# Last attention of the second layer: exponentials split in rows and turned by DMA, in place of TensorE transposes

### What does this kernel compute?

```python
def gat_layer(x, graph, W, b):            # x: 8 x 1024 x features
    h = x @ W
    s = jnp.einsum('bnd,bmd->bnm', h, h) * graph
    s = jnp.where(s == 0.0, NEG_INF, s)
    a = jax.nn.softmax(s, axis=2)
    return jnp.einsum('bnm,bmd->bnd', a, h) + b
heads = jax.vmap(lambda W, b: gat_layer(flow_x, graph, W, b))(Wh, bh)
...
x = jax.nn.leaky_relu(cat, negative_slope=0.01)
out = gat_layer(x, graph, W_out, b_out)   # the last attention, 64 features
return jax.nn.leaky_relu(out, negative_slope=0.01)
```

### What was edited?

PE's f32 transposes and the two PSUM tiles `psE` go. ACT writes the f16 high part from the row tile (`Hn`), POOL the low part (`Ln`), and SP issues two transposing DMAs a tile; four row buffers of each are used in turn. The copy of the attention's product to `OT` moves from ACT to DVE, `HP` holds all batches, and the order of the work behind a batch follows that of the heads. DVE keeps the mask, the bias, `split`, `repeat`, `normalise` and `finish`; POOL keeps the add into X.

```diff
-        psE = [m.ps(f"psE{i}", [P, HALF]) for i in range(2)]
+        Hn = m.sb("Hn", [P, RING, N], F16)
+        Ln = m.sb("Ln", [P, RING, N], F16)
 ...
+            @block.sync
+            def _(sp):
+                def turn(b, t, first=False):
+                    g, half, r = NT * b + t, t // 4, t % 4
+                    if r == 0 and not first:
+                        sp.wait_ge(S["o_ps"], 2 * b + half - 1)
+                        apart(sp, c)
+                    sp.wait_ge(S["hi"], g + 1)
+                    apart(sp, c)
+                    sp.dma_start_transpose(EH[half][:, :, cols(r)], Hn[:, r, :]).then_inc(hi_turned[r], 16)
+                    sp.wait_ge(S["lo"], g + 1)
+                    apart(sp, c)
+                    sp.dma_start_transpose(EL[half][:, :, cols(r)], Ln[:, r, :]).then_inc(lo_turned[r], 16)
 ...
+                def low(b, t, first=False):                      # POOL
+                    pool.wait_ge(S["hi"], g + 1)
+                    if not first or half:
+                        pool.wait_ge(lo_turned[r], 16 * (2 * b + half))
+                    pool.tensor_tensor(out=Ln[:, r, :], in0=Z[:, r, :], in1=Hn[:, r, :], op=ALU.subtract)\
+                        .then_inc(S["lo"], 1)
 ...
-                            for j in range(4):                   # PE
-                                end = pe.transpose(psE[k][:, cols(j)], Z[:, t % 4, cols(4 * k + j)], ident[:, :])
 ...
-                        act.activation(EH[half][:, 4 * k:4 * k + 4, cols(t % 4)],
-                                       psE[k][:, :].rearrange("p (j n) -> p j n", n=P), ACT.Copy).then_inc(S["hi"], 1)
+                    act.activation(Hn[:, r, :], Z[:, r, :], ACT.Copy).then_inc(S["hi"], 1)
 ...
-                        dve.tensor_tensor(out=EL[half][:, 4 * k:4 * k + 4, cols(t % 4)],
-                                          in0=psE[k][:, :].rearrange("p (j n) -> p j n", n=P),
-                                          in1=EH[half][:, 4 * k:4 * k + 4, cols(t % 4)],
-                                          op=ALU.subtract).then_inc(S["lo"], 1)
+                def copy_output(i, early=False):                 # DVE, was ACT
+                    dve.tensor_copy(OT[:, :], psA[:, :]).then_inc(S["ot"], 1)
```

More of the change, by code:

```diff
@@ L1722, in _ @@
                 dve.wait_ge(step, 8)
-        HP = [m.sb(f"HP{q}", [P, NT, 2 * D], F16) for q in range(2)]
+        RING = 4
+        HP = m.sb("HP", [P, NT, B, 2 * D], F16)
         XG = [m.sb(f"XG{q}", [P, N], F16) for q in range(2)]
@@ L1727, in l1_output @@
         XB = [m.sb(f"XB{q}", [P, N], F16) for q in range(2)]
-        mx = m.sb("mx", [P, 4])
-        nb = m.sb("nb", [P, 4])
+        mx = m.sb("mx", [P, RING])
+        nb = m.sb("nb", [P, RING])
         rs = [m.sb(f"rs{q}", [P, NT]) for q in range(2)]
         rinv = m.sb("rinv", [P, 4])
+        Hn = m.sb("Hn", [P, RING, N], F16)
+        Ln = m.sb("Ln", [P, RING, N], F16)
         EH = [m.sb(f"EH{k}", [P, NT, HALF], F16) for k in range(2)]
@@ L1736, in l1_output, with ahead @@
         psS = [m.ps(f"psS{i}", [P, N]) for i in range(2)]
-        psE = [m.ps(f"psE{i}", [P, HALF]) for i in range(2)]
         psA = m.ps("psA", [P, HALF])
         psB = m.ps("psB", [P, HALF])
-        psB16 = psB[:, :].bitcast(F16)
+        psX16 = m.ps("psX", [P, N], F16)
         S = {k: m.sem(k) for k in (
-            "h_hi", "h_lo", "xt_ps", "xt", "xg", "scores", "masked", "bias", "exps", "transposed", "hi", "lo",
+            "h_hi", "h_lo", "xt_ps", "xt", "xg", "scores", "masked", "bias", "exps", "hi", "lo",
             "o_ps", "ot", "on_ps", "rinv", "o1", "o2", "o3", "x")}
+        hi_turned = [m.sem(f"hi_turned{r}") for r in range(RING)]
+        lo_turned = [m.sem(f"lo_turned{r}") for r in range(RING)]
+        def ahead(b, q, t, last):
+            return (b, q, t + 2) if t < NT - 2 else None if last else (b + 1, 1 - q, t - NT + 2)
         def phases(eng, unit):
@@ L1753, in l1_output, with unit @@
         with nc.Block() as block:
+            @block.sync
[11 more added lines that the diff above has]
+                    sp.dma_start_transpose(EL[half][:, :, cols(r)], Ln[:, r, :]).then_inc(lo_turned[r], 16)
+                def unit(b, q, first=False, last=False):
+                    for t in range(NT):
+                        turn(b, t, first)
+                phases(sp, unit)
             @block.gpsimd
             def _(pool):
+                def low(b, t, first=False):
+                    g, half, r = NT * b + t, t // 4, t % 4
+                    pool.wait_ge(S["hi"], g + 1)
[3 more added lines that the diff above has]
+                        .then_inc(S["lo"], 1)
                 def add_x(i, b, half):
@@ L1762, in unit @@
                 def unit(b, q, first=False, last=False):
-                    if not first:
-                        add_x(2 * b - 2, b - 1, 0)
-                        add_x(2 * b - 1, b - 1, 1)
+                    for t in range(NT):
+                        low(b, t, first)
+                        if t == 3 and not first:
+                            add_x(2 * b - 2, b - 1, 0)
+                        if t == 7 and not first:
+                            add_x(2 * b - 1, b - 1, 1)
                 pool.sem_inc(S["x"], FREE)
@@ L1773, in _, with turn @@
             def _(pe):
-                def turn(b, q):
+                def turn(b):
                     pe.wait_ge(S["h_lo"], b + 1)
                     for t in range(NT):
-                        last = pe.transpose(psB16[:, cols(t)], HP[q][:, t, :], c["ident16"][:, :])
+                        last = pe.transpose(psX16[:, cols(t)], HP[:, t, b, :], c["ident16"][:, :])
                     last.then_inc(S["xt_ps"], 1)
@@ L1785, in scores, with turned, attend, turn_output @@
                     last.then_inc(S["scores"], 1)
-                def attend(q, half, j0):
+                def turned(b, half, early=False):
+                    if not early:
+                        pe.wait_ge(S["ot"], 2 * b + half)
+                    for r in range(RING):
+                        pe.wait_ge(hi_turned[r], 16 * (2 * b + half + 1))
+                        pe.wait_ge(lo_turned[r], 16 * (2 * b + half + 1))
+                def attend(b, half, j0):
                     for j in range(j0, j0 + 4):
-                        pe.matmul(psA[:, :], HP[q][:, j, :], EH[half][:, j, :], start=(j == 0), stop=False)
-                        last = pe.matmul(psA[:, :], HP[q][:, j, :], EL[half][:, j, :], start=False, stop=(j == NT - 1))
+                        pe.matmul(psA[:, :], HP[:, j, b, :], EH[half][:, j, :], start=(j == 0), stop=False)
+                        last = pe.matmul(psA[:, :], HP[:, j, b, :], EL[half][:, j, :], start=False, stop=(j == NT - 1))
                     if j0:
                         last.then_inc(S["o_ps"], 1)
-                def turn_output(i):
+                def turn_output(i, early=False):
                     pe.wait_ge(S["ot"], i + 1)
+                    if not early:
+                        pe.wait_ge(S["o1"], i)
                     for t in range(4):
@@ L1799, in turn_output, with behind @@
                     last.then_inc(S["on_ps"], 1)
+                def behind(b, t, early=False):
+                    if t == 1:
+                        turn_output(2 * b - 2, early)
+                    if t == 2:
+                        turned(b - 1, 1)
+                        attend(b - 1, 1, 0)
+                    if t == 3:
+                        attend(b - 1, 1, 4)
+                    if t == 5:
+                        turn_output(2 * b - 1)
                 def unit(b, q, first=False, last=False):
@@ L1802, in unit @@
                     for t in range(NT):
[L1803 to L1807, removed]
+                        new = ahead(b, q, t, last)
+                        if new:
                             if t == NT - 2:
+                                pe.wait_ge(S["xg"], b + 2)
                                 pe.wait_ge(S["xt"], 4 * b + 8)
-                            pe.wait_ge(S["masked"], g + 1)
-                            scores(1 - q, t - NT + 2)
@@ L1812, in unit @@
[L1812 to L1815, removed]
-                            for j in range(4):
-                                end = pe.transpose(psE[k][:, cols(j)], Z[:, t % 4, cols(4 * k + j)], ident[:, :])
-                            end.then_inc(S["transposed"], 1)
-                        if not first:
[L1820 to L1837, removed]
+                            pe.wait_ge(S["masked"], NT * b + t + 1)
@@ L1838, in unit @@
+                            scores(new[1], new[2])
+                        if not first:
+                            behind(b, t)
+                        if t == 1 and not last:
+                            turn(b + 1)
                         if t == 6:
-                            attend(q, 0, 4)
+                            turned(b, 0, first)
+                            attend(b, 0, 0)
                         if t == 7:
```

(98 more changed lines are left out.)

### What does the profiler show before the change?

The page is one execution under the profiler, slowest core; times in us unless marked ns, Lnnn a source line. Parts: engine busy times, 40 slices in busy tenths (PEclk is TensorE's granted clock), DMA queues, the critical chain, the costliest instruction groups (busy, mean ns, idle before and its releaser), DMA issues. The chain is left out here.

```text
span 3138.6 us, 55707 instructions
## 1 busy us (share of the span) xinstructions
PE 2562.4 (82%) x14130; PEld 1266.1 (40%) x14130; DVE 2494.1 (79%) x4175; ACT 2306.8 (73%) x3003; POOL 2029.7 (65%) x1120
## 2 busy tenths in 40 slices
PE   6856666666848999999999999999996887695785
PEld 4411111111434555555555555555553554353231
DVE  5689999999677888888888888888885898434895
ACT  1578888888548888888888888888885776221664
POOL 2379999999637777777777777777774001101786
PEclk9989999999959999999999999999998999796898
DMA  6187787878329999999999999999996000001000
GB/s 197 43 197 210 210 209 207 209 207 211 91 37 181 182 183 184 183 183 183 184 183 183 184 183 182 182 184 183 183 184 113 1 0 1 29 1 45 7 4 27
DMA packets 1147508, 435.36 MB, mean 139 GB/s; under 512 B 1106608, under 2 KB 1109808, under 8 KB 1146288
## 3 DMA queue, kind: packets, MB, share of 16 engines
q1 hardware_dynamic: 1147440, 434.52, 65.4%
HBM read 155.43 MB, written 6.29 MB: 52 GB/s over the span
## 5 line engine op out<-in xcount | busy, mean ns | idle before, releaser
L1364 POOL TENSOR_TENSOR Ln<-Z,Hn 128x1024 f16<-128x1024 f32 x512 | 1093.3, 2135 | 352.9 <-ACT Hn L1524 351.4
L1573 DVE CUSTOM_DVE_ANT_0 Z<-psS,neg 128x1024 f32<-128x1024 f32 x512 | 625.3, 1221 | 179.8 <-PE psS L1409 153.9
L1514 ACT ACTIVATE Z<-Z,nb,TS 128x1024 f32<-128x1024 f32 x512 | 630.5, 1232 | 129.6 <-DVE nb L1583 128.2
L845 POOL TENSOR_TENSOR X<-elu,cc 128x1024 f32<-128x1024 f32 x256 | 601.8, 2373 | 50.0 <-DVE elu L905 25.7
L1524 ACT ACTIVATE Hn<-Z 128x1024 f16<-128x1024 f32 x512 | 541.2, 1057 | 55.9 <-ACT Z L1514 42.3
L1409 PE MATMUL psS<-XT,GT 128*128 (+1 forms) x2048 | 530.5, 382 | 3.8 <-DVE mx L1573 1.6
L1425 PE MATMUL psAtt<-EH,XP 128*128 128x512 f16 x1024 | 391.6, 382 | 62.1 <-DMA EL<-Ln 60.7
L1426 PE MATMUL psAtt<-EL,XP 128*128 128x512 f16 x1024 | 391.0, 382 | 0.0
L926 ACT ACTIVATE elu<-v,aggP 128x1024 f32<-128x1024 f32 x256 | 294.0, 1149 | 77.6 <-DVE v L897 73.1
L860 PE MATMUL psB<-BS,SEL 128*128 (+1 forms) x512 | 162.4, 400 | 219.0 <-DVE v L897 212.2
L897 DVE SCALAR_TENSOR_TENSOR v<-hT,aggP,psB 128x1024 f32<-128x1024 f32 x256 | 325.5, 1271 | 12.5 <-PE psB L860 11.9
(11 more groups left out here) (341 smaller groups left out, 4444.9 us busy)
## 6 DMA issues: line engine op xcount, KB each, us to landing
cc<-coef_rows SPq DMA_DIRECT2D x512, 256.0 KB, 4.1
EH<-Hn SPq DMA_TRANSPOSE x512, 3.3
EL<-Ln SPq DMA_TRANSPOSE x512, 3.3
adjT<-in_adjT SPq DMA_DIRECT2D x4, 1024.0 KB, 12.1
adjn<-in_adj SPq DMA_DIRECT2D x8, 512.0 KB, 5.9
X<-in_x SPq DMA_DIRECT2D x2, 2048.0 KB, 9.8
gP<-in_xT SPq DMA_DIRECT2D x8, 256.0 KB, 5.3
adjT<-adjH SPq DMA_DIRECT2D x1, 2048.0 KB
```

The costliest lines, as they stand in the source:

```text
L845: pool.tensor_tensor(out=y[:, k, :], in0=el[:, k, :], in1=cc[:, k, :], op=ALU.mult)\
L1364: pool.tensor_tensor(out=Ln[:, r, :], in0=Z[:, r, :], in1=Hn[:, r, :], op=ALU.subtract)\
L1514: act.activation(Z[:, r, :], Z[:, r, :], ACT.Exp, bias=nb[:, r:r + 1], scale=TS[q][:, 0:1], accum_out=rs[q][:, t:t + 1]).then_inc(S["exps" ...
L1573: dve.tensor_tensor_reduce(out=Z[:, r, :], in0=psS[t % 2][:, :], in1=neg[:, t, :], scale=1.0, scalar=LOWEST, op0=ALU.add, op1=ALU.max, acc ...
```

### How fast was the old version?

| what | value |
|---|---|
| time, median of 3 runs | 3142.12 us (3140.84 to 3143.25) |
| profiled execution's own time, and its span | 3140.36 us, 3138.6 us |
| mean granted PE clock | 0.947 |
| busy over the span: PE, DVE, ACT, POOL | 82%, 79%, 73%, 65% |
| 2500 to 2520 us, in the last attention: PE, DVE, ACT, POOL busy of 20 us | 16.89, 18.16, 14.82, 0.73 |
| 1500 to 1523 us, in the heads: PE, DVE, ACT, POOL busy of 23 us | 21.93, 17.78, 20.82, 18.10 |
| DMA share in those two stretches | 0.00, 0.97 |
| heads: POOL's `Ln` subtraction, one | 2135 ns |
| heads: transposing DMA, issue to landing, median | 3.3 us |
| last attention: last add into X starts | 2660.9 us |

### What did the forecast say?

DVE set the pace before; afterwards the heads' pace, set at least as much by SP and the DMA engines, would. Sum: 3142 - 32 (loop) + 8 (drain) + 4 (delayed DVE operations) = 3122, stated as 3120 us, range 3108 to 3134.

### Did it help?

The edit cost 0.66% of the run time.

The changed kernel takes 3163.35 us (median of 4, 3162.72 to 3163.53) against 3142.68 us before, a ratio of 1.0066 (95% interval 1.0049 to 1.0084): slower by 20.7 us, where 3120 us and a gain were forecast.

What follows compares the result with a forecast made beforehand.

Steps and rivals of the forecast that it cites:

- DVE is the limit before: Last attention: DVE, busy 18.16 of 20 us, sets the pace; the change takes off its subtractions, 87.4 us in all.
- Its need without them: Last attention: DVE, rid of the subtractions but given sixteen output copies, would need about 2.4 us a tile.
- The forecast pace: Last attention's loop: runs at the heads' 2.86 us a tile, so 63 intervals take 180 us, 32 us less.
- DVE operations on SBUF tiles would be delayed by POOL: `split`, `repeat`, `finish`: half of ten operations a batch wait 0.8 us for POOL's subtraction, costing about 4 us in all.
- The way to the other side: Last attention: all ten operations delayed 0.85 us or more, DVE needs 27 us a batch, 3150 us; slower given 0.06.
- The drain: After the last mask: low part, its landing and PE's cooled clock put the end 23 us behind, not 15.6; 8 us.

### Why was the prediction wrong?

The main cause of the measured outcome: POOL's new subtraction of 2186 ns a tile keeps DVE's operations on SBUF tiles waiting until it ends. With that subtraction cut to 128 of 1024 columns, and nothing else changed in the loop, the kernel took 3132.8 us instead of 3163.4; with POOL given the missing work back on tiles that nobody waits for, it took 3167.3. A second cause is the order of PE's and DVE's work, worth 14.4 us alone (3149.0 us with PE turning outputs and features one tile later and DVE copying one tile earlier) and 12.5 us beside the cut. Without either the kernel takes 3120.3 us. Turning the output later and nothing else gained nothing (3164.7 us).

- DVE is the limit before, and the change takes its two subtractions a tile off it: this held. DVE was busy 183 of 200 us before and 139 after. Its need without them was put somewhat high, at about 2.4 us a tile: 3.37 less 1.37 for the subtractions and 0.16 more for the copies are 2.16. The forecast pace did not hang on it.
- Freed of them, the loop runs at the pace of the transfers in the eight heads' loop, which splits its rows in the same way, 2.86 us a tile, 32 us less in all: this step failed. The pace was 227.2 us over 63 tiles, 3.61 us, with DMA engines busy only 64%. The step compared sums of work with the transfers and left out that PE and DVE work in order and wait for each other: turnings of the output and of the next features stood ahead of scores, behind DVE's copy and `split` (its making of the next batch's f16 features), and PE stood 52.3 us for that copy. A pace close to the heads', 2.88 us a tile, was reached only with both the order altered and POOL's subtraction cut.
- DVE operations on SBUF tiles would be delayed by POOL, five a batch by 0.8 us: the mechanism was right, and so was the amount, 32 us over eight batches, where the rows show about 27. What failed is its price. The forecast charged 4 us, the part by which DVE's sum would exceed the transfers' pace, and let the rest vanish in DVE's spare time; with POOL's subtraction cut the kernel took 30.6 us less, and the masks' span fell by 33.8 us. In a loop in which PE waits for DVE's features and copies, and DVE for PE's scores, the delay lay on the path. Nor was it spread evenly: in the timeline POOL's subtraction starts while the first operation of `split` runs, and the second meets nearly all of it (2062 ns on average, 751 alone), while the second pair of copies of the next features met none (424 ns before and after).
- The way to the other side that the forecast named, 3150 us with all ten such operations of a batch delayed by 0.85 us or more and DVE needing 27 us a batch again, came near in time but not in its mechanism. The delays came to about 3.4 us a batch, not 8.5, and DVE was busy 139 of 200 us, about 21 us of a batch of 30.5; the rest it stood idle, mostly for PE's scores.
- The drain was put at 8 us longer. From the last mask's start to the last add's it grew from 14.9 to 19.7 us, 4.8 us, and to 22.1 us with the order altered and the subtraction cut. That kernel's 3120.3 us are the forecast's terms at work, 30.8 us less in the loop and 7.2 more in the drain, once the two things are gone that the forecast left out or priced too low.

The Trainium skill (SBUF — State Buffer, Who interferes with whom) states the rule behind it: DVE and GpSimd share one pair of SBUF ports as an exclusive lock, held for a whole instruction. A DVE instruction with two SBUF inputs contends there with a GpSimd instruction that reads SBUF, and so does one in a two-port mode, while one with at most one SBUF input outside those modes does not. The traces agree: with POOL busy, the operation of `split` on two SBUF tiles and the f16 copy from SBUF to SBUF grew (751 to 2062 ns, 415 to 923 ns), and the mask on one PSUM and one SBUF tile did not (1219 to 1221 ns). No row names the mode of the copy.

Left open: PE's granted clock fell from 1.00 to 0.79 of full speed in the middle 200 us of the stage, a mean of stretches at its two levels, 2.4 and 1.2 GHz, while PE's busy time in these 200 us fell from 178 to 135 us, and its score products grew from about 390 to 441 ns on average. It stood at 0.87 with the short subtraction and at 0.90 with the order altered too. How much of the 43 us hangs on the clock was not separated; it may have a part in the masks' span falling by 33.8 us where the delays were about 27. Nor was it tried to take the port away from DVE's side, for example by splitting all batches ahead of the loop.

### What carries over to other kernels?

Moving work from DVE to POOL is no pure gain: list the DVE operations that read SBUF and write SBUF in the same loop, and charge their delay to the time in full, not only what exceeds another engine's pace, unless the chain of waits shows spare time (here about 27 us of delay cost 30.6 us). An operation that is released along with a POOL instruction can meet nearly all of it, and another none. When the limiting engine is relieved, read the new pace from the chain of waits between in-order engines, not from the busiest engine's sum: PE stood 52.3 us at turnings of the output that waited for DVE's copy, with the next scores behind them. And an order taken over from another stage has to be read anew where it comes to stand: here altering it gave 14.4 us.

### What did the runs show of the hardware?

A wait for POOL's subtraction counts as busy time in the profile: the second operation of `split` has only 0.27 us of idle time ahead of it, for DVE's own operation before, and a longer duration, 2062 ns for 751 ns of work, so that DVE's busy time held some 27 us of waiting. Relieving other waits can feed this one: with the order altered DVE stood 34.5 us less for scores, and its operations on SBUF stretched by 22 us more, the last one of `finish` to 1727 ns from 424.
